# Turning the exponentials' low halves of layer 0 of attention on TensorE, with copies by ScalarE, in place of DMA transposes

## The chip, the core and the metric

The kernel runs on one core of a Trainium2 chip. The metric is the device time of one execution in microseconds (us), the median of several runs. The core has five engines that each work through a queue of their own in program order: TensorE (PE, matmuls and transposes into PSUM), VectorE (DVE), ScalarE (ACT), GpSimd (POOL) and SyncE (SP, which here only issues DMAs). They wait for each other through semaphores that the kernel sets by hand.

## The reference

A stack of four graph layers over 3125 nodes with 256 features and 50000 edges, with a layer norm and a residual after each. The change lies in the second, which is four layers of attention over the edges:

```python
def _agnn_layer(h, src, dst, beta, num_nodes):
    h_norm = h * jax.lax.rsqrt(jnp.sum(h * h, axis=-1, keepdims=True) + EPS)
    cos = jnp.sum(h_norm[src] * h_norm[dst], axis=-1)
    logits = beta * cos
    m = jax.ops.segment_max(logits, dst, num_segments=num_nodes)
    ex = jnp.exp(logits - m[dst])
    denom = jax.ops.segment_sum(ex, dst, num_segments=num_nodes)
    alpha = ex / (denom[dst] + EPS)
    msg = alpha[:, None] * h[src]
    return jax.ops.segment_sum(msg, dst, num_segments=num_nodes)
...
h = feats
for i in range(N_LAYERS):
    h = _agnn_layer(h, src, dst, betas[i], num_nodes)
    h = jax.nn.relu(h)
```

## The kernel before

The kernel computes attention densely. The nodes are padded to 3200 and cut into 25 windows of 128 destinations. For each window there is a row of L, 128 by 3200: the logarithm of how many edges lead from each source to each destination (a very low number where there are none). The logits are the cosines times beta plus that logarithm, so that the exponential of a cell is counted as often as there are edges.

`attention(layer, ...)` builds one of the four layers as a block of five engine programs. A window w goes through them like this:

- **SP** loads the counts of the window (L1057). In layer 0 it first waits until GpSimd has scattered the edges that belong to it (`front_done`, `back_done`). It also stores the logarithms for the later layers (L1067), and issues the DMA transposes of the exponentials' halves (`turn_high`, L1093; `turn_low`, L1098). In its part for w it does: load of w+3, turn_high of w+1, turn_low of w+1, store of w+3.
- **ScalarE** takes the logarithm (`logs`, L1236), after which VectorE masks the row (`mask`, L1345). It takes the exponentials in two shares and copies each to fp16, the high half (`exps`, L1228 and L1231), and squares the finished window (`square`, L1249). In its part for w: square of w-1, logarithm of w+3, exponentials of w+2.
- **PE** does the cosines (`scores`, L1158) in eight chunks of 400 columns, six matmuls each, in banks 0 to 3 in turn, so that chunk c waits until VectorE has taken chunk c-4. Then it mixes (`mix`, L1182): 25 tiles of the turned exponentials by the node features, each high times high, high times low and low times high, in bank 6 or 7. In its part for w: scores of w+2, then mix of w.
- **VectorE** makes the logits from PSUM (`logit`, L1360). Between the first four chunks it computes the low halves of the window before (`low`, L1416: exponential minus its high half, as fp16); before the last two chunks it masks the next window's row. Then it takes the maximum (L1372), whose negative (L1373) releases the exponentials. It scales the mixed window into the node features (`finish`, L1434).
- **GpSimd** in layer 0 goes on scattering the late edges into the counts (L300).

In layer 0 the program is written out window by window, in the later layers it is a loop. `e_low` counts the low halves that are ready, `turned_in` the transposes that have landed (16 each), `mixed` and `done` the mixed and finished windows. k is the window's parity and picks one of two buffers: of the halves (`parts`), of the turned halves (`PT`), and of the mixing banks. At the end of the layer PE, ScalarE and VectorE prepare the next layer's normalised features through banks 0 to 3 (`tail`, `high_pair`, `next_lows`), between the last three mixes.

Of the kernel before, what the change touches and what calls it, by code (L numbers as in the profile page):

```python
# [7 lines left out]
F16 = mybir.dt.float16  # L8
# [5 lines left out]
P = 128  # L14
# [4 lines left out]
W = -(-N // P)  # L19
# [63 lines left out]
def wait_pos(eng, sem, value):  # L83

    if not (isinstance(value, int) and value <= 0):
        eng.wait_ge(sem, value)
# [24 lines left out]
class Program:  # L111
# [809 lines left out]
    def attention(self, layer, T, HS, betas, places, ss):  # L921
# [4 lines left out]
        nc, ps, H = self.nc, self.ps, self.X  # L926
        srcf, spare, home, away = places
        n = f"l{layer}_"
        eps_added, rooted, inverted = (self.sem(n + x) for x in ("eps", "root", "inv"))
        scaled, turned, t_high, t_low = (self.sem(n + x) for x in ("scaled", "turned", "thigh", "tlow"))  # L930
# [12 lines left out]
        max_ready, exp_ready, e_high, e_low = (self.sem(n + x) for x in ("max", "exp", "ehigh", "elow"))  # L943
        turned_in, merged = self.sem(n + "turned_in"), self.sem(n + "merged")
        carry_in = self.sem(n + "carry_in")
        mixed, done, chain = (self.sem(n + x) for x in ("mixed", "done", "chain"))
        with ExitStack() as ctx:
            L = self.sb(ctx, n + "L", [P, 2 if layer else 3, NPAD])
# [75 lines left out]
            def half(h):  # L1024

                return slice(h * NPAD // shares, (h + 1) * NPAD // shares)

            def run(eng, body, count):

                if layer == 0:  # L1030
                    for j in range(count):
                        body(j, j % 2)
                else:
                    for_pairs(eng, body, count)
# [10 lines left out]
            def _(sp):  # L1045
# [38 lines left out]

                def turn_high(w, k):

                    wait_pos(sp, turned_in, 32 * w)
                    sp.sem_inc(sp_tick, 1)
                    wait_pos(sp, mixed, w - 1)
                    sp.sem_inc(sp_tick, 1)  # L1090
                    sp.wait_ge(e_high, shares * (w + 1))
                    sp.sem_inc(sp_tick, 1)
                    sp.dma_start_transpose(PT[0][:, k, :, :], parts[0][:, k, :]).then_inc(turned_in, 16)  # L1093

                def turn_low(w, k):
                    sp.wait_ge(e_low, w + 1)
                    sp.sem_inc(sp_tick, 1)
                    sp.dma_start_transpose(PT[1][:, k, :, :], parts[1][:, k, :]).then_inc(turned_in, 16)  # L1098
# [31 lines left out]
            def _(pe):  # L1130
# [41 lines left out]
                def mix(w, k, turns=()):  # L1172
                    if isinstance(w, int) and w == 0:
                        pe.wait_ge(h_low, HALVES)
                    pe.wait_ge(turned_in, 32 * (w + 1))
                    wait_pos(pe, done, w - 1)
                    for t in range(W):
                        if t == W // 2:
                            for j in turns:
                                tail(j)  # L1180
                        for a, b in ((0, 0), (0, 1), (1, 0)):
                            last = nc.tensor.matmul(ps[:, 6 + k, 0:D], PT[a][:, k, t, :], HS[b][:, t, :],  # L1182
                                                    start=(t, a, b) == (0, 0, 0), stop=(t, a) == (W - 1, 1))
                    last.then_inc(mixed, 1)

                def window_part(w, k, ahead=True, turns=()):
                    first = isinstance(w, int) and w == 0
                    if ahead and not first:
                        scores(w + 2)
                    if layer and (w + 1 < W if isinstance(w, int) else True):  # L1190
                        if first:
                            merge(0, 0)
                        merge(w + 1, 1 - k)
                    mix(w, k, turns)
                    if first:
                        scores(2)

                pe.wait_ge(consts, 2 if layer else 1)
                if layer == 0:
# [1 line left out]
                        head(j)  # L1201
                scores(0)
                scores(1)
                run(pe, window_part, W - 3)
                window_part(W - 3, 0)
                for j in range(len(ahead_pairs))[0:4]:
# [7 lines left out]
            def _(act):  # L1214
# [8 lines left out]
                def exps(w, k):  # L1223
                    act.wait_ge(max_ready, w + 1)
                    wait_pos(act, e_low, w)
                    wait_pos(act, turned_in, 32 * (w - 1))
                    for h in range(shares):
                        nc.scalar.activation(Ex[:, half(h)], L[:, buf(w, k), half(h)], ACT.Exp, bias=neg[:, k:k + 1],  # L1228
                                             accum_out=den_of[:, k, h:h + 1]).then_inc(exp_ready, 1)
                        act.wait_ge(exp_ready, shares * w + h + 1)  # L1230
                        nc.scalar.copy(parts[0][:, k, half(h)], Ex[:, half(h)]).then_inc(e_high, 1)  # L1231
# [13 lines left out]
                def square(w, k):  # L1245

                    act.wait_ge(done, w + 1)
                    wait_pos(act, resquared, w - 1)
                    nc.scalar.activation(square_out[:, k, :], window(H, at(w)), ACT.Square,  # L1249
                                         accum_out=ss[:, bass.ds(at(w), 1)]).then_inc(resquared, 1)  # L1250

                def logs_ahead(w, k):
                    if layer == 0:
# [2 lines left out]

                        nc.scalar.activation(warm[:], floor[:], ACT.Exp).then_inc(warmed, 1)

                def window_part(w, k, ahead=True):
                    if not (isinstance(w, int) and w == 0):  # L1260
                        square(w - 1, 1 - k)
                    if ahead:
                        logs_ahead(w + 3, 1 - k)
                    if isinstance(w, int) and w == 0:
                        totals(0, 0)
                    totals(w + 1, 1 - k)
                    if not ahead and spans:
                        next_norms()
                    exps(w + 2, k)
# [15 lines left out]
                run(act, window_part, W - 3)  # L1285
                window_part(W - 3, 0, ahead=False)
                square(W - 3, 0)
                for j, i in list(enumerate(ahead_pairs))[0:4]:
                    high_pair(act, j, i, 0, next_turned, next_high)
                totals(W - 1, 0)  # L1290
                square(W - 2, 1)
                for j, i in list(enumerate(ahead_pairs))[4:8]:
                    high_pair(act, j, i, 0, next_turned, next_high)
                for j, i in list(enumerate(ahead_pairs))[8:]:
# [44 lines left out]
            def _(dve):  # L1339
# [70 lines left out]
                def low(w, k, part):  # L1410
                    if part * shares % LOWS == 0:
                        dve.wait_ge(e_high, shares * w + part * shares // LOWS + 1)
                    if part == 0:
                        wait_pos(dve, turned_in, 32 * (w - 1))
                    cols = slice(part * NPAD // LOWS, (part + 1) * NPAD // LOWS)
                    ins = nc.vector.tensor_tensor(parts[1][:, k, cols], Ex[:, cols], parts[0][:, k, cols],  # L1416
                                                  ALU.subtract)
                    if part == LOWS - 1:
                        ins.then_inc(e_low, 1)
# [845 lines left out]
```

## Time and profile before

| | |
|---|---|
| median of three runs | 3858.47 us (3851.95 to 3865.24) |
| the profiled execution | 3860.66 us, of it the span of the trace 3858.9 us |
| busy share of the span | PE 85%, DVE 73%, ACT 45%, POOL 62% |
| layer 0 of attention | from about 985 to 1612 us of the span |
| PE's granted clock over the span | 0.938 |

Times in the rows are counted from the span's start. A timeline row has the start, the duration, the engine, the line, the operation with out<-in and shapes, and in brackets how long the engine sat idle in front of it and what ended that. In a row of groups the numbers behind the bar are the busy time and the mean duration in ns, then the idle time in front of them with what ended most of it. PEclk is the share of PE's full clock of 2.4 GHz that was granted; 0.5 is its lower level, 1.2 GHz.

### The profile page before, as it was taken

The page shows a single profiled execution, that of the slowest core. Times are in us where ns is not written, and L with a number is a line of the kernel's source. Part 1 is how long each engine was busy: PE and PEld are TensorE (multiplying, and loading weights), DVE is VectorE, ACT ScalarE, POOL GpSimd, SP SyncE. Part 2 cuts the span into 40 slices and gives each one's busy share as a digit, 9 for nine tenths or more (in the row PEclk, how much of TensorE's full clock was granted, in tenths as well). Part 3 has the DMA queues.
Part 4 walks back from the last instruction along what each step waited for, and adds up shares of the span by engine and source line. Part 5 has one row for each costly group of instructions (what it writes and reads, how often), then busy time and mean ns, then how long its engine had stood idle before and what let it go on. Part 6 is the DMA issues. An engine that isn't in the chain of part 4 may idle for free. (4 is left out here: it accounts for less than half of the span.)

```text
span 3858.9 us, 69319 instructions
## 1 busy us (share of the span) xinstructions
PE 3269.4 (85%) x19240; PEld 2314.1 (60%) x19240; DVE 2825.1 (73%) x6133; ACT 1755.7 (45%) x3275; POOL 2373.4 (62%) x1790
## 2 busy tenths in 40 slices
PE   2898988987388776889998999988999797788877
PEld 1555555556255454667776677766777555566653
DVE  8677777754576675789897889878988565666664
ACT  1677777774455555533434343443333222222224
POOL 2577777776788885155655555555555525777770
PEclk9899999998699888989999999999999899999997
DMA  9833333343698997699997999979999815556551
GB/s 348 265 75 80 76 76 76 76 74 20 166 214 184 228 227 185 164 216 231 231 232 155 216 227 237 226 147 211 232 232 231 174 43 140 157 159 161 158 150 35
DMA packets 1200277, 649.66 MB, mean 168 GB/s; under 512 B 965330, under 2 KB 1160316, under 8 KB 1198524
## 3 DMA queue, kind: packets, MB, share of 16 engines
q1 hardware_dynamic: 1018188, 490.13, 52.6%
q0 software_dynamic: 164816, 130.66, 19.8%
q10 hardware_dynamic: 17056, 26.51, 2.0%
q8 instruction: 71, 1.16, 0.1%
q14 instruction: 146, 1.20, 0.1%
HBM read 371.18 MB, written 112.08 MB: 125 GB/s over the span
## 5 line engine op out<-in xcount | busy, mean ns | idle before, releaser
L1318 POOL DMA_INDIRECT sums<-l_total,l_place x450 | 746.3, 1658 | 616.8 <-issue 293.7
L1158 PE MATMUL ps<-Thi 128*128 128x400 f16 x1600 | 553.7, 346 | 191.1 <-DVE l_L L1360 177.1
L1182 PE MATMUL ps<-Hhi,l_PThi 128*128 128x256 f16 x2500 | 685.1, 274 | 10.6 <-DMA l_PTlo<-l_elo 10.6
L1182 PE MATMUL ps<-Hlo,l_PThi 128*128 128x256 f16 x2500 | 685.0, 274 | 0.0
L1182 PE MATMUL ps<-Hhi,l_PTlo 128*128 128x256 f16 x2500 | 684.8, 274 | 0.0
L535 PE MATMUL ps<-prod,oh 128*128 128x512 f32 x880 | 507.6, 660 | 80.9 <-ACT prod L480 59.2
L405 POOL DMA_INDIRECT rows<-in_x_blocks,rec x440 | 424.1, 964 | 229.0 <-issue 128.0
L300 POOL DMA_INDIRECT counts<-times,cell x280 | 503.5, 1798 | 92.7 <-issue 90.9
L1158 PE MATMUL ps<-Tlo,Thi 128*128 128x400 f16 x1600 | 552.4, 345 | 0.0
L1158 PE MATMUL ps<-Thi,Tlo 128*128 128x400 f16 x1600 | 551.0, 344 | 0.0
L1360 DVE SCALAR_TENSOR_TENSOR l_L<-ps,betas,l_L 128x400 f32<-128x400 f32 x800 | 478.4, 626 | 94.2 <-PE ps L1158 58.5
L1228 ACT ACTIVATE l_E<-l_L,l_neg 128x3200 f32<-128x3200 f32 (+1 forms) x125 | 303.6, 2429 | 471.4 <-DVE l_neg L1373 471.4
L1879 POOL DMA_INDIRECT h_rows<-rows,h_sd x440 | 416.5, 947 | 140.0 <-issue 114.3
L480 ACT ACTIVATE prod<-rows,ra 128x128 f32<-128x128 f32 x1320 | 427.8, 388 | 0.0
L1416 DVE TENSOR_TENSOR l_elo<-l_E,l_ehi 128x800 f16<-128x800 f32 x400 | 390.3, 982 | 30.8 <-ACT l_ehi L1231 30.6
L1158 PEld LDWEIGHTS ps<-Thi 128*128 (+1 forms) x1600 | 161.0, 101 | 341.9 <-DVE l_L L1360 181.9
L1372 DVE TENSOR_REDUCE l_mx<-l_L 128x1 f32<-128x3200 f32 x100 | 348.6, 3486 | 3.3
L1907 PE MATMUL ps<-h_msg,h_oh 128*128 128x256 f32 x880 | 254.8, 414 | 110.9 <-ACT h_msg L1920 107.6
L1920 ACT ACTIVATE h_msg<-h_pre 128x512 f32<-128x512 f32 x220 | 138.5, 630 | 422.7 <-DVE h_pre L1957 420.3
L537 PEld LDWEIGHTS ps<-prod,oh 128*128 128x128 f32 x880 | 177.9, 202 | 231.1 <-issue 231.1
L1231 ACT CAST l_ehi<-l_E 128x3200 f16<-128x3200 f32 (+1 forms) x125 | 290.7, 2325 | 3.9
L476 ACT ACTIVATE prod<-rows,ra 128x256 f32<-128x256 f32 x440 | 218.9, 498 | 126.6 <-DMA rows<-in_x_blocks,rec 94.1
(244 smaller groups left out, 5760.2 us busy)
## 6 DMA issues: line engine op xcount, KB each, us to landing
l_L<-counts SPq DMA_DIRECT2D x100, 1600.0 KB
counts<-l_L SPq DMA_DIRECT2D x25, 1600.0 KB, 6.8
l_ids<-in_ids SPq DMA_DIRECT2D x75, 384.0 KB
h_attr<-in_attr SPq DMA_DIRECT2D x220, 128.0 KB
counts<-zeros ACTq DMA_DIRECT2D x13, 1600.0 KB, 18.0
counts<-zeros SPq DMA_DIRECT2D x12, 1600.0 KB, 27.3
l_attr<-in_attr SPq DMA_DIRECT2D x75, 192.0 KB
sums<-l_total,l_place POOLq DMA_INDIRECT x450
```

Source lines behind the costliest of these rows:

```text
L300: pool.indirect_dma_start(out=self.io["counts"], out_offset=bass.IndirectOffsetOnAxis(ap=self.cell[:, t:t + 1], axis=0), in_=self.times[:, ...
L405: pool.indirect_dma_start(out=rows[:, k, q, :], out_offset=None, in_=io["x_blocks"], in_offset=bass.IndirectOffsetOnAxis(ap=rec[:, k, q, 0 ...
L480: last_op = nc.scalar.activation(prod[:, r, D + (m - 1) * P:D + m * P].rearrange("p (c i) -> p c i", c=2), both, ACT.Copy, scale=ra[:, b % ...
L535: nc.tensor.matmul(out[:, 0:512], oh[:, r, :], prod[:, r, 0:512], start=q == 0, stop=q == 1)
L1158: last = nc.tensor.matmul(ps[:, c % 4, 0:SC], T[a][:, t, q], T[b][:, t, cols], start=(t, a, b) == (0, 0, 0), stop=(t, a) == (1, 1))
L1182: last = nc.tensor.matmul(ps[:, 6 + k, 0:D], PT[a][:, k, t, :], HS[b][:, t, :], start=(t, a, b) == (0, 0, 0), stop=(t, a) == (W - 1, 1))
L1228: nc.scalar.activation(Ex[:, half(h)], L[:, buf(w, k), half(h)], ACT.Exp, bias=neg[:, k:k + 1], accum_out=den_of[:, k, h:h + 1]).then_inc( ...
L1318: pool.indirect_dma_start(out=self.io["sums"], out_offset=bass.IndirectOffsetOnAxis(ap=place[:, k, q:q + 1], axis=0), in_=total[:, k, q, : ...
L1360: nc.vector.scalar_tensor_tensor(row, ps[:, c % 4, 0:SC], betas[:, layer:layer + 1], row, ALU.mult, ALU.add).then_inc(logits, 1)
L1372: t.link(dve, nc.vector.tensor_reduce(mx[:, k:k + 1], L[:, buf(w, k), :], AX.X, ALU.max))
L1416: ins = nc.vector.tensor_tensor(parts[1][:, k, cols], Ex[:, cols], parts[0][:, k, cols], ALU.subtract)
L1879: pool.indirect_dma_start(out=rows[:, k, q, :], out_offset=None, in_=io["rows3"], in_offset=bass.IndirectOffsetOnAxis(ap=sd[:, k, q, 0:1], ...
```

## The change

In layer 0 alone, SP's `turn_low` does nothing more, and `turned_in` counts 16 a window (`landing`). PE gets `turn_lows`: 25 transposes of 128x128, fp16, into PSUM, in groups of 8, 8, 8 and 1 tiles. Groups 0 and 1 go to banks 4 and 5, group 2 to the window's mixing bank, and group 3 to bank 4 again, which therefore first waits until group 0 has been copied. ScalarE gets `move_lows`: four copies from these banks into the turned low halves. `mix` waits for all four. PE does `turn_lows` of w+1 behind the mix of w, ScalarE does `move_lows` of w behind the square of w-1.

```diff
+        landing = 32 if layer else 16
...
+            def low_group(k, g):
+
+                bank = (4, 5, 6 + k, 4)[g]
+                tiles = slice(8 * g, min(8 * g + 8, W))
+                return ps[:, bank, :].bitcast(F16)[:, 0:(tiles.stop - tiles.start) * P], tiles
...
                 def turn_low(w, k):
+                    if layer == 0:
+                        return
...
-                    pe.wait_ge(turned_in, 32 * (w + 1))
+                    pe.wait_ge(turned_in, landing * (w + 1))
+                    if layer == 0:
+                        pe.wait_ge(low_moved, 4 * (w + 1))
...
+                def turn_lows(w, k):
+
+                    pe.wait_ge(e_low, w + 1)
+                    wait_pos(pe, done, w - 1)
+                    for g in range(4):
+                        if g == 3:
+                            pe.wait_ge(low_moved, 4 * w + 1)
+                        elif w:
+                            pe.wait_ge(low_moved, 4 * w)
+                        out, tiles = low_group(k, g)
+                        for x, t in enumerate(range(tiles.start, tiles.stop)):
+                            last = nc.tensor.transpose(out[:, x * P:(x + 1) * P], parts[1][:, k, t * P:(t + 1) * P],
+                                                       self.ident16[:])
+                        last.then_inc(low_turned, 1)
...
                     mix(w, k, turns)
                     if first:
                         scores(2)
+                    if layer == 0 and w + 1 < W:
+                        turn_lows(w + 1, 1 - k)
...
                 scores(0)
                 scores(1)
+                if layer == 0:
+                    pe.wait_ge(t_low, len(late))
+                    turn_lows(0, 0)
...
+                def move_lows(w, k):
+
+                    if layer:
+                        return
+                    wait_pos(act, mixed, w - 1)
+                    for g in range(4):
+                        act.wait_ge(low_turned, 4 * w + g + 1)
+                        out, tiles = low_group(k, g)
+                        nc.scalar.copy(PT[1][:, k, tiles, :].rearrange("p t q -> p (t q)"), out).then_inc(low_moved, 1)
+
                 def window_part(w, k, ahead=True):
                     if not (isinstance(w, int) and w == 0):
                         square(w - 1, 1 - k)
+                    move_lows(w, k)
                     if ahead:
                         logs_ahead(w + 3, 1 - k)
...
                 window_part(W - 3, 0, ahead=False)
                 square(W - 3, 0)
+                move_lows(W - 2, 1)
...
                 square(W - 2, 1)
+                move_lows(W - 1, 0)
```

PE's queue, where the mix of a window in the middle of layer 0 ends and the scores three windows on begin. Before (Thi and Tlo are the halves of the normalised features, Hhi and Hlo those of the features, l_PThi and l_PTlo the turned exponentials):

```order
L1182 MATMUL ps<-Hlo,l_PThi 128x256
L1182 MATMUL ps<-Hhi,l_PTlo 128x256
L1158 MATMUL ps<-Thi 128x400 [waits a_once]
L1158 MATMUL ps<-Tlo,Thi 128x400
L1158 MATMUL ps<-Thi,Tlo 128x400
```

And now, with the waits (a_own and a_once are the names that an earlier stage gave to the semaphores which count the low halves and the logits here; l_elo is the low halves):

```order
L1194 MATMUL ps<-Hlo,l_PThi 128x256
L1194 MATMUL ps<-Hhi,l_PTlo 128x256
L1209 MATMUL ps<-ident,l_elo 128x128 [waits l0_low_moved,l0_done,a_own]
L1209 MATMUL ps<-ident,l_elo 128x128 x7
L1209 MATMUL ps<-ident,l_elo 128x128 [waits l0_low_moved]
L1209 MATMUL ps<-ident,l_elo 128x128 x7
L1209 MATMUL ps<-ident,l_elo 128x128 [waits l0_low_moved]
L1209 MATMUL ps<-ident,l_elo 128x128 x7
L1209 MATMUL ps<-ident,l_elo 128x128 [waits l0_low_moved]
L1168 MATMUL ps<-Thi 128x400 [waits a_once]
L1168 MATMUL ps<-Tlo,Thi 128x400
```

Between the mix and the scores stand 25 transposes, and the last of them waits for a copy by ScalarE.

ScalarE's queue over the same stretch, from one window's exponentials to the next's. Before (a_kept, a_own, a_spotted, a_keys and a_rows_in6 are again names of an earlier stage):

```order
L1228 ACTIVATE l_E,l_den_of<-l_L,l_neg 128x1600
L1231 CAST l_ehi<-l_E 128x1600 [waits a_keys]
L1249 ACTIVATE l_square_out,squares<-X 128x256 [waits a_rad,l0_done]
L1236 ACT_TABLE_LOAD
L1236 ACTIVATE l_L<-l_L,l_floor 128x3200 [waits a_rows_in6]
```

And now:

```order
L1260 ACTIVATE l_E,l_den_of<-l_L,l_neg 128x1600
L1263 CAST l_ehi<-l_E 128x1600 [waits a_keys]
L1281 ACTIVATE l_square_out,squares<-X 128x256 [waits a_rad,l0_done]
L1299 COPY l_PTlo<-ps 128x1024 [waits l0_low_turned,l0_mixed]
L1299 COPY l_PTlo<-ps 128x1024 [waits l0_low_turned] x2
L1299 COPY l_PTlo<-ps 128x128 [waits l0_low_turned]
L1268 ACT_TABLE_LOAD
L1268 ACTIVATE l_L<-l_L,l_floor 128x3200 [waits a_rows_in6]
```

The four copies stand behind the exponentials and the square and ahead of the logarithm.

## Rows read from the trace of the kernel before

**Rows 1.** Groups of instructions in layer 0 of attention, 985 to 1612 us:

```profile
L300 POOL DMA_INDIRECT counts<-times,cell x242 | 443.8, 1834 | 80.5 <-issue 78.7 <-DMA counts<-times,cell 1.8
L1182 PE MATMUL ps<-Hhi,l_PThi 128*128 128x256 f16 x625 | 171.2, 274 | 8.0 <-DMA l_PTlo<-l_elo 8.0
L1360 DVE SCALAR_TENSOR_TENSOR l_L<-ps,betas,l_L 128x400 f32<-128x400 f32 x200 | 121.2, 627 | 43.9 <-DMA counts<-l_L 32.1 <-PE ps L1158 11.8
L1345 DVE SCALAR_TENSOR_TENSOR l_L<-l_L 128x3200 f32<-128x3200 f32 x25 | 87.3, 3492 | 127.3 <-ACT l_L L1236 127.3
```

**Rows 2.** Timeline of ScalarE, an undisturbed window:

```profile
1312.62 1.63 ACT L1228 ACTIVATE l_E<-l_L,l_neg 128x1600 f32<-128x1600 f32 x1 [6.84 <-DVE l_neg L1373]
...
1319.50 1.28 ACT L1236 ACT_TABLE_LOAD   x1
```

**Rows 3.** Timeline of VectorE around the same window:

```profile
1304.29 3.49 DVE L1345 SCALAR_TENSOR_TENSOR l_L<-l_L 128x3200 f32<-128x3200 f32 x1 [1.06 <-ACT l_L L1236]
...
1315.83 0.63 DVE L1360 SCALAR_TENSOR_TENSOR l_L<-ps,betas,l_L 128x400 f32<-128x400 f32 x1 [2.27 <-DMA counts<-l_L]
...
1323.80 3.49 DVE L1345 SCALAR_TENSOR_TENSOR l_L<-l_L 128x3200 f32<-128x3200 f32 x1 [1.02 <-ACT l_L L1236]
```

**Rows 4.** Timeline of SP, the load of window 11's counts:

```profile
1254.86 0.39 SPq L1057 DMA_DIRECT2D l_L<-counts  x1
```

**Rows 5.** Timeline of PE, fp32 transposes at the end of layer 0:

```profile
1588.48 1.91 PE L1000 MATMUL ps<-ident,l_L 128*128 128x128 f32 x16
```

**Rows 6.** Groups of ScalarE over the whole span, copies from PSUM:

```profile
L831 ACT COPY turn<-ps 128x640 f32<-128x640 f32 x25 | 17.1, 686 | 18.6 <-PE ps L803 18.5
...
L2120 ACT COPY hT<-ps 128x128 f32<-128x128 f32 x2 | 0.4, 268 | 0.0
```

**Rows 7.** Timeline of PE, scores behind two idle times of different length:

```profile
1411.34 0.51 PE L1158 MATMUL ps<-Thi 128*128 128x400 f16 x1 [4.98 <-DVE l_L L1360]
...
1412.98 0.54 PE L1158 MATMUL ps<-Thi,Tlo 128*128 128x400 f16 x1
...
1414.98 0.54 PE L1158 MATMUL ps<-Thi,Tlo 128*128 128x400 f16 x1
...
1316.52 0.34 PE L1158 MATMUL ps<-Thi 128*128 128x400 f16 x1 [1.78 <-DVE l_L L1360]
```

**Rows 8.** Busy time by stretch: PE, PEld, DVE, ACT, POOL; then PEclk, DMA share, GB/s:

```profile
1411.60:1415.70 4.10, 4.10 (x14) 1.78 (x13) 3.80 (x5) 4.05 (x7) 3.49 (x3) 0.52 1.03 234
1302.40:1310.60 8.20, 8.20 (x77) 7.36 (x76) 7.10 (x6) 3.35 (x3) 7.29 (x4) 1.00 1.20 204
```

**Rows 9.** Timeline of VectorE, logits of window 2, their mask and maximum:

```profile
1064.68 0.63 DVE L1360 SCALAR_TENSOR_TENSOR l_L<-ps,betas,l_L 128x400 f32<-128x400 f32 x1 [8.86 <-PE ps L1158]
...
1071.55 3.48 DVE L1345 SCALAR_TENSOR_TENSOR l_L<-l_L 128x3200 f32<-128x3200 f32 x1
...
1076.14 3.49 DVE L1372 TENSOR_REDUCE l_mx<-l_L 128x1 f32<-128x3200 f32 x1
```

**Rows 10.** Timeline of ScalarE: exponentials' end (window 1), starts (2, 3, 10, 20, 23, 24):

```profile
1061.87 1.28 ACT L1236 ACT_TABLE_LOAD   x1
...
1079.85 1.63 ACT L1228 ACTIVATE l_E<-l_L,l_neg 128x1600 f32<-128x1600 f32 x1 [10.53 <-DVE l_neg L1373]
...
1099.35 1.63 ACT L1228 ACTIVATE l_E<-l_L,l_neg 128x1600 f32<-128x1600 f32 x1 [6.84 <-DVE l_neg L1373]
...
1273.61 1.63 ACT L1228 ACTIVATE l_E<-l_L,l_neg 128x1600 f32<-128x1600 f32 x1 [6.84 <-DVE l_neg L1373]
...
1512.67 1.63 ACT L1228 ACTIVATE l_E<-l_L,l_neg 128x1600 f32<-128x1600 f32 x1 [6.84 <-DVE l_neg L1373]
...
1571.17 1.63 ACT L1228 ACTIVATE l_E<-l_L,l_neg 128x1600 f32<-128x1600 f32 x1 [6.84 <-DVE l_neg L1373]
...
1586.05 1.63 ACT L1228 ACTIVATE l_E<-l_L,l_neg 128x1600 f32<-128x1600 f32 x1 [1.75 <-DVE l_neg L1373]
```

**Rows 11.** Timeline of VectorE, the last finish of the layer:

```profile
1611.43 0.48 DVE L1434 TENSOR_SCALAR X<-ps,l_rden 128x256 f32<-128x256 f32 x1 [2.78 <-PE ps L1182]
```

More of the change, by code:

```diff
@@ L945, in attention @@
         carry_in = self.sem(n + "carry_in")
+        low_turned, low_moved = self.sem(n + "low_turned"), self.sem(n + "low_moved")
+        landing = 32 if layer else 16
         mixed, done, chain = (self.sem(n + x) for x in ("mixed", "done", "chain"))
@@ L1085, in turn_high @@
                 def turn_high(w, k):
-                    wait_pos(sp, turned_in, 32 * w)
+                    wait_pos(sp, turned_in, landing * w)
                     sp.sem_inc(sp_tick, 1)
@@ L1225, in exps @@
                     wait_pos(act, e_low, w)
-                    wait_pos(act, turned_in, 32 * (w - 1))
+                    wait_pos(act, turned_in, landing * (w - 1))
                     for h in range(shares):
@@ L1412, in low @@
                         dve.wait_ge(e_high, shares * w + part * shares // LOWS + 1)
-                    if part == 0:
+                    if part == 0 and layer:
                         wait_pos(dve, turned_in, 32 * (w - 1))
+                    elif part == 0:
+                        wait_pos(dve, low_turned, 4 * (w - 1))
                     cols = slice(part * NPAD // LOWS, (part + 1) * NPAD // LOWS)
```

## The prediction

> **What bounds the kernel now.** I looked first at where layer 0 of attention stands in the span (from 985 to 1612 us) and at its groups of instructions [rows 1]. Two things are to be seen there. The work that the change removes holds up almost nobody: the only idle time that ends with the landing of the low halves' transposes is 8.0 us of PE's, in front of the mixing matmuls. And the engine with long waits for a neighbour is VectorE: 127.3 us in front of the mask, until ScalarE's logarithm is done, and 32.1 us in front of the first logit chunk of a window, until the store of the logarithms has landed.
>
> The timelines of ScalarE and VectorE in an undisturbed window [rows 2, 3] show the ring behind the 127.3 us. ScalarE begins the exponentials of a window at 1312.62 and is through with them and the square of a finished window at 1319.50, when the table load for the next logarithm starts; that logarithm releases VectorE's mask (at 1304.29 after 1.06 us of idle time), then come two logit chunks, the maximum and the next exponentials. From one mask to the next, 1304.29 to 1323.80, it is 19.5 us. The store's landing (VectorE idle 2.27 us until 1315.83) lies inside this ring beside the exponentials, and VectorE begins the next window's chunk 3.2 us after the exponentials began: the two engines work on two windows at once. PE has room: it does chunks 0 to 3 of the next window ahead.
>
> Some windows are longer, because the counts come late from GpSimd, whose 242 scatters fill 443.8 us of this stage [rows 1]: SP could issue the load for window 11 only at 1254.86 [rows 4]. These hold-ups are tied to GpSimd's own times and not to the ring.
>
> **The change, part by part.** *Removed:* 25 DMA transposes (one a window). They stand on SP's queue ahead of the store, so the store issues a little earlier; no more than the 32.1 us of VectorE and the 8.0 us of PE can go with them, and only where these are what is late.
>
> *Added on PE:* 25 transposes a window. Sixteen fp32 ones of the same 128x128 shape took 1.91 us [rows 5], 0.12 us each; fp16 ones I take at no more than that and at no less than half. The 24 of groups 0 to 2 are then 1.4 to 2.9 us. The Trainium skill's page "TensorE: Matmul & The Clock Gate", Part 4 (PE-mode transpose), has about 275 ns for one in a kernel. By it the 24 would take 6.6 us, which the wait below would just still hide, and only the last two windows would grow, by some 4 us together, to 3948 for the sum below; no row here has it.
>
> *Added on ScalarE:* three copies of 1024 columns and one of 128 from PSUM. A copy of 640 columns took 686 ns and one of 128 took 268 [rows 6], so 0.82 ns a column: 1024 columns come to 1.0 us, and a window's four to 3.3 us. That is fp32; with fp16 in PSUM I have no row, so I bound one copy from half to twice, 0.5 to 2.0 us.
>
> *Added waits, which decide.* The copies stand behind the exponentials and the square and ahead of the logarithm. Alone that lengthens the ring from 19.5 to 22.8 us. But group 3 uses bank 4 again, which group 0 had, so PE waits inside turn_lows(w+1) until ScalarE has copied group 0 of w+1, and ScalarE comes to this only after the exponentials of w+2. Behind that wait PE's queue holds all chunks of scores(w+3), and VectorE's logits wait for these. So the logits of w+3, which now begin 3.2 us after the exponentials of w+2 began, will begin only when these have ended. The overlap of the two engines goes, and the new ring is a chain through three engines:
>
> Exponentials and square take 6.88 [rows 2], the copy of group 0 takes 1.0, the hand-over to PE and the one transpose of group 3 take 0.2.
>
> Then comes the first score chunk, and PE has idled by then: the last chunk of a window is done at about 18.5, mixing takes 8.2 [rows 8] and ends at 26.7, or 0.6 after the next exponentials began, the transposes are done at 3.5, and group 0's copy ends at 7.9: about 4 us. After 4.98 us of idle time PE's matmuls are slow [rows 7]: the sixth starts 1.64 after the first and lasts 0.54, in a stretch whose granted clock is 0.52 [rows 8], the 1.2 GHz level. That is 2.2, and 2.3 with 0.1 for the hand-over.
>
> The second chunk is late too: the twelfth matmul starts 3.64 after the first [rows 7], so its logit starts at 4.3, where VectorE would be ready at 2.3 + 1.44 (a logit with a part of the low halves: 1064.68 to 1071.55 is four such pairs and two logits of 0.55 [rows 9]). That is 0.5 more.
>
> From the first logit to the maximum, with the mask in it and no wait in front, it is 11.46 (1064.68 to 1076.14 [rows 9]). The mask's logarithm is ready in time: copies, table load and logarithm end at 6.9 + 3.3 + 1.3 + 3.0 = 14.5 after the exponentials' start, and the mask is reached at 17.8. From the maximum to the exponentials it is 3.71 (1076.14 [rows 9] to 1079.85 [rows 10]).
>
> The sum, 6.88 + 1.0 + 0.2 + 2.3 + 0.5 + 11.46 + 3.71, is 26.1 us a window. The wait for the store, the loads on SP and the high halves' transposes all lie far inside it.
>
> *Start.* Exponentials of window 1 end at 1061.87 [rows 10], as now. Then 3.4 for four copies and the hand-over; mix(0), which waits for all four, 8.2 at the full clock [rows 8] and 2 more because PE idled in front of it; one chunk 1.3 (half of the slow one's 2.2, and hand-overs); 11.46 and 3.71. Exponentials of window 2 start at 1091.9, not 1079.85; of window 3 at 1118.0, not 1099.35 [rows 10].
>
> *Middle.* Twenty windows of 26.1 bring window 23 to 1640.0 against 1571.17: 68.8 late. Does GpSimd hold up any? Windows 10 and 20 start their exponentials now at 1273.61 and 1512.67 after late counts; in the forecast at 1300.7 and 1561.7. The counts are there by then, and GpSimd's hold-ups (on average 22.9 us a window from 10 to 23 with them) are covered by the longer ring.
>
> *End.* No mask stands among window 24's logits, 3.4 less (the row at 1071.55 [rows 9]): 22.7, so 1662.7 against 1586.05, 76.7 late. From there to the last finish it takes 25.4 now (1611.43 [rows 11]). Then: exponentials and square 6.9, four copies 3.3, mix(23) 8.2, finish and square about 1, four copies 3.3, mix(24) 8.2 with eight fp32 transposes 1.0, and 0.7 for hand-overs: 32.6, so 7.2 more. The stage ends 84 us later; nothing behind it changes.
>
> The profiled execution took 3860.66 us (span 3858.9); 3860.7 + 84 = 3944.7. The median of the runs is 2.2 lower. I predict 3944.
>
> **The rivals.**
> *Full clock.* If PE's clock stays up in front of the first chunk, as after 1.78 us of idle time (next matmul 0.34 us, [rows 7]), 1.0 and 0.5 go: 24.6 a window, 22 windows, 33 us less: 3911. It needs the transposes to last until nearly 6 us after the exponentials' start; at 0.12 us each they don't. Chance 0.10.
>
> *Only the copies count.* PE's wait at group 3 turns out to be short, because ScalarE finds its copies early. The ring is 22.8 us, and GpSimd's late counts hide much: window 20 stays at 1512.67, three windows of 3.3 more follow, then 3 and the end's 7: about 20 us, 3881. Against it: on ScalarE the copies of w+1 stand behind exps(w+2) in program order, and these need scores that PE does earlier, so there is no way past. Chance 0.06.
>
> *Faster.* The DMA transposes might be what really holds the windows, through the one queue on which loads and stores stand behind them. Then the removal takes away the 32.1 and the 8.0 us and puts the copies into the 6.84 us that ScalarE idles a window [rows 2]: 3820. The point from which it decides: scores(w+3) must start within 3.2 us of the exponentials, as now, so group 0 must be copied before them. The order says the opposite. The Trainium skill's page "VectorE: DVE Perf Modes", section "The three transpose paths", speaks for this side: 390 ns for a 128x128 transpose on TensorE, 1309 ns through DMA; by it 25 of them would be 23 us a window cheaper. The trace gives nobody who waits for those microseconds, but for the 8.0 us. Chance 0.04.
>
> *Copies dearer.* With 2.0 us a copy of 1024 columns, only group 0's lies on the ring (the logarithm would be ready at 17.8, the mask is reached at 18.8): 22 us, and 6 at the end: 3973. If the slow clock also reaches the third chunk, 0.7 a window or 15 us more: 3988. Chance of either 0.11.
>
> **How the numbers follow.** The forecast has 0.66. It and the two cases with the same ring (0.10 below, 0.11 above) hold 0.87; their range is 3900 (full clock with copies at half their price) to 3988. Left out are 3881, 3820 and 0.03 for what I have missed. About 0.3%, 12 us, is what a measurement of this kernel can tell from no change. Slower by more are the forecast, full clock, dearer copies and most of the case of the copies alone (0.05 of its 0.06): 0.92. Within: the rest of it and what I have missed, 0.04. Faster: 0.04.
>
> **What would show it.** In the profile after: VectorE's first logit of a window idle for PE and no longer for the store, some 10 us after the exponentials' start; maxima 26 us apart from window 3 on, without the long gaps at 10 and 20; on PE an idle time of about 4 us in front of scores in each window, after the transpose with ScalarE's copy as releaser, and a granted clock near 0.5 in the chunk behind it; no idle time of ScalarE for counts. Maxima 24.6 apart say full clock; 22.8 with the gaps at 10 and 20, only the copies. Wrong altogether it would be if logits went on starting within 4 us of the exponentials.

## The result and the profile after

The changed kernel takes 3944.15 us (median of four runs, 3941.27 to 3944.81), the kernel before 3861.84 us in the runs beside it: a ratio of 1.0211 with a 95% interval of 1.0191 to 1.0232, 82 us slower. The profiled execution took 3941.27 us, its span is 3939.5 us, 80.6 more than before. Layer 0 of attention, whose last finish started at 1611.43 [rows 11], has it at 1690.68; what comes behind it takes 2248.8 us of the span, 2247.5 before.

The groups of layer 0 after the change (985 to 1696 us; the columns as in [rows 1]):

```profile
L300 POOL DMA_INDIRECT counts<-times,cell x244 | 428.6, 1757 | 77.9 <-issue 76.7 <-DMA counts<-times,cell 1.2
...
L1405 DVE SCALAR_TENSOR_TENSOR l_L<-ps,betas,l_L 128x400 f32<-128x400 f32 x200 | 121.5, 629 | 227.9 <-PE ps L1168 227.6
...
L1390 DVE SCALAR_TENSOR_TENSOR l_L<-l_L 128x3200 f32<-128x3200 f32 x25 | 87.1, 3483 | 22.1 <-ACT l_L L1268 22.1
...
L1209 PE MATMUL ps<-ident,l_elo 128*128 128x128 f16 x625 | 44.7, 222 | 154.6 <-ACT l_PTlo L1299 154.6
...
L1168 PE MATMUL ps<-Thi 128*128 128x400 f16 x404 | 156.9, 388 | 40.3 <-DVE l_L L1405 37.7 <-POOL l_attr L1347 2.5
```

VectorE's two waits have changed places. The mask waits 22.1 us for the logarithm, not 127.3, and the logits wait 227.6 us for PE, where it was 11.8 for PE and 32.1 for the store [rows 1]. PE waits 154.6 us in front of transposes, for ScalarE's copies. In front of the scores it waits 37.7 us for VectorE's logits, where it was 153.6 in the same stage before. So most of PE's waiting has moved from VectorE to ScalarE, and VectorE's logits now wait behind it.

The copies by shape, in the same stretch:

```profile
L1299 ACT COPY l_PTlo<-ps 128x1024 f16<-128x1024 f16 x75 | 70.5, 1009 | 0.0
...
L1299 ACT COPY l_PTlo<-ps 128x128 f16<-128x128 f16 x25 | 7.2, 286 | 0.0
```

One window of the new ring, first on ScalarE, from one exponentials' start to the next but one (1300.98, 1326.41 and 1352.29):

```profile
1300.98 1.63 ACT L1260 ACTIVATE l_E<-l_L,l_neg 128x1600 f32<-128x1600 f32 x1 [10.34 <-DVE l_neg L1418]
...
1307.35 0.41 ACT L1281 ACTIVATE l_square_out<-X 128x256 f32<-128x256 f32 x1
...
1307.76 2.99 ACT L1299 COPY l_PTlo<-ps 128x1024 f16<-128x1024 f16 x4
1310.76 1.28 ACT L1268 ACT_TABLE_LOAD   x1
...
1326.41 1.63 ACT L1260 ACTIVATE l_E<-l_L,l_neg 128x1600 f32<-128x1600 f32 x1 [9.88 <-DVE l_neg L1418]
...
1352.29 1.63 ACT L1260 ACTIVATE l_E<-l_L,l_neg 128x1600 f32<-128x1600 f32 x1 [10.33 <-DVE l_neg L1418]
```

then on PE, behind the mix, for this window and the one after it:

```profile
1301.75 1.50 PE L1209 MATMUL ps<-ident,l_elo 128*128 128x128 f16 x24
1308.80 0.29 PE L1209 MATMUL ps<-ident,l_elo 128*128 128x128 f16 x1 [5.55 <-ACT l_PTlo L1299]
1308.88 0.54 PE L1168 MATMUL ps<-Thi 128*128 128x400 f16 x1
...
1310.55 0.54 PE L1168 MATMUL ps<-Thi,Tlo 128*128 128x400 f16 x1
...
1311.87 0.33 PE L1168 MATMUL ps<-Thi 128*128 128x400 f16 x1
...
1334.23 0.29 PE L1209 MATMUL ps<-ident,l_elo 128*128 128x128 f16 x1 [6.07 <-ACT l_PTlo L1299]
1334.31 0.54 PE L1168 MATMUL ps<-Thi 128*128 128x400 f16 x1
...
1336.97 0.54 PE L1168 MATMUL ps<-Thi,Tlo 128*128 128x400 f16 x1
```

and on VectorE:

```profile
1311.23 0.63 DVE L1405 SCALAR_TENSOR_TENSOR l_L<-ps,betas,l_L 128x400 f32<-128x400 f32 x1 [8.72 <-PE ps L1168]
...
1318.09 3.48 DVE L1390 SCALAR_TENSOR_TENSOR l_L<-l_L 128x3200 f32<-128x3200 f32 x1
...
1322.70 3.49 DVE L1417 TENSOR_REDUCE l_mx<-l_L 128x1 f32<-128x3200 f32 x1
```

PE ends its 24 transposes 2.3 us after the exponentials began and then stands still for 5.55 us. Group 0's copy starts when the square is done, at 6.78, and 1.04 later PE does the last transpose and the scores. Their first logit starts at 1311.23, 10.25 after the exponentials, where it was 3.2 [rows 2, 3]. From there on nothing waits: 11.47 to the maximum and 3.71 to the next exponentials, 25.43 in all. The next window takes 25.88, and so on in turn, 25.76 on average from window 3 to window 23 (1120.39 to 1635.49, shown below).

The granted clock in the first stretch of scores of these two windows (columns as in [rows 8]):

```profile
1308.90:1312.00 3.10, 3.10 (x11) 1.44 (x12) 0.77 (x2) 3.08 (x4) 2.65 (x2) 0.52 1.12 209
1334.30:1339.30 5.00, 5.00 (x17) 2.33 (x18) 2.28 (x4) 4.97 (x5) 4.17 (x3) 0.51 1.09 161
```

And where the windows 2, 3, 23 and 24 start their exponentials, against 1079.85, 1099.35, 1571.17 and 1586.05 [rows 10], with SP's load of window 11's counts, before at 1254.86 [rows 4]:

```profile
1094.50 1.63 ACT L1260 ACTIVATE l_E<-l_L,l_neg 128x1600 f32<-128x1600 f32 x1 [21.95 <-DVE l_neg L1418]
...
1120.39 1.63 ACT L1260 ACTIVATE l_E<-l_L,l_neg 128x1600 f32<-128x1600 f32 x1 [10.34 <-DVE l_neg L1418]
...
1635.49 1.63 ACT L1260 ACTIVATE l_E<-l_L,l_neg 128x1600 f32<-128x1600 f32 x1 [10.34 <-DVE l_neg L1418]
...
1657.58 1.63 ACT L1260 ACTIVATE l_E<-l_L,l_neg 128x1600 f32<-128x1600 f32 x1 [1.75 <-DVE l_neg L1418]
```

```profile
1272.90 0.38 SPq L1065 DMA_DIRECT2D l_L<-counts  x1
```

From window 2 on, GpSimd no longer holds up any window: the gaps between exponentials all lie between 25.4 and 26.4 us up to window 23, and the load for window 11 now waits for the ring, 18 us after the time at which GpSimd allowed it before.

### The profile page after: what moved, and what is told of

It is laid out like the page before. It is cut to its first block and busy times, and to the rows that moved or that the text cites. A ratio compares the mean times of both kernels' runs of the same rounds, so it can differ in the third digit from the quotient of the medians.

```text
span 3939.5 us, 70668 instructions
## 1 busy us (share of the span) xinstructions
PE 3316.2 (84%) x19865; PEld 2359.4 (60%) x19865; DVE 2822.6 (72%) x6133; ACT 1830.0 (46%) x3375; POOL 2353.1 (60%) x1790
## 5 line engine op out<-in xcount | busy, mean ns | idle before, releaser
L300 POOL DMA_INDIRECT counts<-times,cell x280 | 485.2, 1733 | 89.5 <-issue 88.2
L1463 DVE TENSOR_TENSOR l_elo<-l_E,l_ehi 128x800 f16<-128x800 f32 x400 | 390.9, 983 | 20.5 <-ACT l_ehi L1263 20.1
```

What stands on the lines that cost most here:

```text
L300: pool.indirect_dma_start(out=self.io["counts"], out_offset=bass.IndirectOffsetOnAxis(ap=self.cell[:, t:t + 1], axis=0), in_=self.times[:, ...
```

## The experiments

Theory A is the prediction's: PE's wait for group 0's copy closes a ring through ScalarE, PE and VectorE. Rival B puts all of it down to the 3.0 us of copies that ScalarE has to do ahead of the logarithm. The copies behind the logarithm, the two doubled copies and the busy PE are one execution each; the other kernels are medians of 6 to 12. Times of single executions are compared by the end of layer 0 where a few us matter: what follows the layer took 2239 to 2255 us from kernel to kernel, though none of these touches it.

**Group 3 in a place of its own.** The wait for the copy becomes a wait for the finished window whose bank is used.

```diff
-                bank = (4, 5, 6 + k, 4)[g]
+                bank = (4, 5, 6 + k, 7 - k)[g]
+                at0 = 512 if g == 3 else 0
...
-                            pe.wait_ge(low_moved, 4 * w + 1)
+                            wait_pos(pe, done, w)
```

> One part undone: group 3 goes into the idle half of the other mixing bank and waits only for that bank's finished window, not for ScalarE's copy of group 0. Theory A (PE's wait for that copy closes a ring through ScalarE, PE and VectorE, 25.8 us a window): PE starts the next scores right behind the mix, logits start again about 3 us after the exponentials, and the ring is the old one plus the copies, 19.5 + 3.0 = 22.5 us a window; GpSimd's late counts hide some of that, so about 20 us over the kernel before, near 3880. Rival B (the 3.0 us of copies that ScalarE has to do more, ahead of the logarithm, are the whole cause): nothing changes, 25 to 26 us a window and 3940 to 3945.

Measured: 3880.78 us, a ratio of 1.0055 (1.0032 to 1.0078) to the kernel before. VectorE's first logit and its mask in a window whose exponentials started at 1292.87, then ScalarE's exponentials of windows 18, 19 and 20 (the last is held up by GpSimd's counts):

```profile
1295.38 0.64 DVE L1406 SCALAR_TENSOR_TENSOR l_L<-ps,betas,l_L 128x400 f32<-128x400 f32 x1 [1.57 <-PE ps L1169]
...
1306.93 3.49 DVE L1391 SCALAR_TENSOR_TENSOR l_L<-l_L 128x3200 f32<-128x3200 f32 x1 [4.01 <-ACT l_L L1269]
```

```profile
1455.79 1.63 ACT L1261 ACTIVATE l_E<-l_L,l_neg 128x1600 f32<-128x1600 f32 x1 [6.84 <-DVE l_neg L1419]
...
1478.18 1.63 ACT L1261 ACTIVATE l_E<-l_L,l_neg 128x1600 f32<-128x1600 f32 x1 [6.84 <-DVE l_neg L1419]
...
1518.70 1.63 ACT L1261 ACTIVATE l_E<-l_L,l_neg 128x1600 f32<-128x1600 f32 x1 [6.84 <-DVE l_neg L1419]
```

The logits start 2.5 us after the exponentials again, and the mask waits for ScalarE's logarithm again. The ring is 1478.18 - 1455.79 = 22.4 us, as A has it without PE's wait for ScalarE. GpSimd's hold-up at window 20 is back (40.5 us behind window 19); window 10 comes 22.55 behind window 9, so nearly nothing is left of the hold-up there. The 63 us between the medians of this kernel and the changed one (58 between the ends of layer 0 in their traces) are the price of one wait in front of one transpose. B's 3940 to 3945 is out; what B names, 3.0 us of copies on ScalarE, is left as 2.9 us a window and 24 us in all. Of the 21 us by which layer 0 ends later here than in the kernel before, 6 are counts that GpSimd delivers later (the table at the end of this section).

**The copies behind the logarithm.**

```diff
-                    move_lows(w, k)
                     if ahead:
                         logs_ahead(w + 3, 1 - k)
+                    move_lows(w, k)
```

> One size changed: on ScalarE the four copies stand behind the logarithm, its two table loads and the small exponential, ahead of the next exponentials, where ScalarE idles. Theory A: the copy of group 0 releases PE's scores, so it comes 1.28 + 2.96 + 1.28 + 0.2 = 5.7 us later and each window grows from 25.8 to about 31.5 us; 22 windows, about +125 us, near 4067. Rival B: the logarithm no longer waits for the copies, the ring goes back to 19.5 to 20 us and the time to 3880 or less.

Measured: 4068.97 us, one execution. The exponentials of windows 3 and 23, and the first logit of a window:

```profile
1125.11 1.63 ACT L1260 ACTIVATE l_E<-l_L,l_neg 128x1600 f32<-128x1600 f32 x1 [16.12 <-DVE l_neg L1418]
...
1756.42 1.63 ACT L1260 ACTIVATE l_E<-l_L,l_neg 128x1600 f32<-128x1600 f32 x1 [16.13 <-DVE l_neg L1418]
```

```profile
1329.89 0.63 DVE L1405 SCALAR_TENSOR_TENSOR l_L<-ps,betas,l_L 128x400 f32<-128x400 f32 x1 [15.09 <-PE ps L1168]
```

The ring is (1756.42 - 1125.11) / 20 = 31.57 us, 5.8 more than in the changed kernel, as A has it. Freeing the logarithm from the copies, which by B is the cure, costs 125 us. What matters is when group 0 is copied, not how much ScalarE has to do ahead of the mask.

**One copy doubled, on the ring and off it.** A second copy of the same columns goes to a buffer `again`; in the first kernel for group 0 (shown), in the second for groups 1 and 2.

```diff
                     for g in range(4):
                         act.wait_ge(low_turned, 4 * w + g + 1)
                         out, tiles = low_group(k, g)
+                        if g in (0,):
+                            nc.scalar.copy(again[:, g % 2, 0:(tiles.stop - tiles.start) * P], out)
```

> One cost doubled: group 0's 1024 columns are copied twice (the first time to a place of their own). Theory A: this copy lies on the ring, +0.9 to 1.0 us in each of some 24 windows, +22 to 25 us, about 3967. Rival B expects the same, so this run is read beside the next one. A theory C, by which the copies are hidden altogether: no change.

> One cost doubled: groups 1 and 2 are each copied twice, 1.7 to 2.0 us more on ScalarE a window, while group 0's copy stays as it is. Theory A: they lie beside the score chunks, and the mask's logarithm is still ready before the mask is reached, so 25.8 us a window and no more than 5 us over the changed kernel in all (from the last two windows, where mixing waits for all four). Rival B: +1.7 to 2.0 us a window, about +42 us, near 3986.

Measured: 3962.66 us with group 0's copy doubled, 3934.57 us with the other two. Exponentials of windows 3 and 23 in the first, then in the second:

```profile
1122.08 1.63 ACT L1261 ACTIVATE l_E<-l_L,l_neg 128x1600 f32<-128x1600 f32 x1 [9.95 <-DVE l_neg L1421]
...
1660.75 1.63 ACT L1261 ACTIVATE l_E<-l_L,l_neg 128x1600 f32<-128x1600 f32 x1 [10.33 <-DVE l_neg L1421]
```

```profile
1117.92 1.63 ACT L1261 ACTIVATE l_E<-l_L,l_neg 128x1600 f32<-128x1600 f32 x1 [8.22 <-DVE l_neg L1421]
...
1632.25 1.63 ACT L1261 ACTIVATE l_E<-l_L,l_neg 128x1600 f32<-128x1600 f32 x1 [8.50 <-DVE l_neg L1421]
```

That is 26.93 and 25.72 us a window, against 25.76. The 1.0 us copy costs 1.2 us a window where PE waits for it (where the other 0.2 comes from was not tried), and twice as much copying costs nothing right behind it. Layer 0 ends at 1718.10 in the first and at 1691.66 in the second, 27 and 1 us later than in the changed kernel; that the second's execution is 6.7 us shorter than the changed kernel's profiled one (3941.27) comes from what follows the layer. B falls here too.

**PE kept busy in the wait.** Forty-eight matmuls into bank 0, which is free by then, fill most of the wait.

```diff
                         if g == 3:
+                            if 0 < w < W - 2:
+                                pe.wait_ge(logits, NSC * (w + 2) - 3)
+                                for _ in range(48):
+                                    nc.tensor.matmul(ps[:, 0, 0:D], HS[0][:, 0, 0:P], HS[0][:, 0, :], start=True, stop=True)
                             pe.wait_ge(low_moved, 4 * w + 1)
```

> One suspected cost taken away: while PE waits for the copy of group 0 it does 48 matmuls of 256 columns (about 5.2 us) into a score bank that is free, so that it hardly idles in front of the scores. Theory A with its clock term: the first chunk then runs at the 2.4 GHz level, its logit begins some 1.0 us earlier and the second chunk is in time, so 24.4 to 24.7 us a window instead of 25.8, 22 windows, about 27 us less than the changed kernel, near 3917. Rival (the slow first chunk is the hand-over from ScalarE or the bank, not the clock): 25.8 us a window, 3940 to 3945.

Measured: 3908.33 us. PE around the end of a wait, then the exponentials of windows 3 and 23:

```profile
1288.53 5.40 PE L1207 MATMUL ps<-Hhi 128*128 128x256 f16 x48
1295.21 0.23 PE L1213 MATMUL ps<-ident,l_elo 128*128 128x128 f16 x1 [1.27 <-ACT l_PTlo L1303]
1295.27 0.33 PE L1168 MATMUL ps<-Thi 128*128 128x400 f16 x1
...
1296.12 0.33 PE L1168 MATMUL ps<-Thi,Tlo 128*128 128x400 f16 x1
```

```profile
1116.70 1.63 ACT L1264 ACTIVATE l_E<-l_L,l_neg 128x1600 f32<-128x1600 f32 x1 [9.87 <-DVE l_neg L1422]
...
1604.37 1.63 ACT L1264 ACTIVATE l_E<-l_L,l_neg 128x1600 f32<-128x1600 f32 x1 [8.84 <-DVE l_neg L1422]
```

Behind 1.27 us of idle time the matmuls last 0.33 us, not 0.54, and the sixth starts 0.85 after the first. The ring is 24.38 us, every window alike from window 3 to 23, and layer 0 ends 34 us earlier than in the changed kernel: 27.4 us of it in these twenty windows, the rest at the start and the end of the layer, so somewhat more than the 27 in all that were expected. So 1.4 of the 25.8 us were the clock, where the prediction had 1.5.

**The same work in another order.** PE turns groups 0 to 2 of the next window ahead of a mix and group 3 behind it; ScalarE copies groups 0 to 2 behind the logarithm and only group 3 ahead of it.

```diff
+                    split = layer == 0 and 0 < w < W - 2
+                    if split:
+                        turn_lows(w + 1, 1 - k, range(3))
                     mix(w, k, turns)
...
+                    if split:
+                        turn_lows(w + 1, 1 - k, range(3, 4))
...
-                    move_lows(w, k)
+                    if layer == 0:
+                        move_lows(w, k, range(3, 4) if w else range(4))
                     if ahead:
                         logs_ahead(w + 3, 1 - k)
+                    if layer == 0:
+                        move_lows(w + 1, 1 - k, range(3))
```

> The same work in another order: PE turns groups 0 to 2 of the next window ahead of a mix and group 3 behind it, and ScalarE copies groups 0 to 2 behind the logarithm, where it idles, and only group 3's 128 columns ahead of it. Theory A: no engine waits for the turn any more, logits start about 3 us after the exponentials, the ring is the old one plus one small copy, 19.5 + 0.3 = 19.8 us, with GpSimd's late counts as before: 3855 to 3870. Rival (25 transposes and 3.0 us of copies a window are too much beside the rest, wherever they stand): 22 us a window or more, 3880 and above. The faster rival of the prediction (the DMA transposes were what held the windows): 3820 to 3840.

Measured: 3865.43 us, a ratio of 1.0016 (1.0005 to 1.0027) to the kernel before, whose median in these runs is 3861.76. ScalarE's large copies and the idle time left behind them, then windows 20 and 21:

```profile
1286.04 2.82 ACT L1308 COPY l_PTlo<-ps 128x1024 f16<-128x1024 f16 x3
1292.97 1.63 ACT L1269 ACTIVATE l_E<-l_L,l_neg 128x1600 f32<-128x1600 f32 x1 [4.11 <-DVE l_neg L1430]
...
1517.09 1.63 ACT L1269 ACTIVATE l_E<-l_L,l_neg 128x1600 f32<-128x1600 f32 x1 [4.11 <-DVE l_neg L1430]
...
1536.74 1.63 ACT L1269 ACTIVATE l_E<-l_L,l_neg 128x1600 f32<-128x1600 f32 x1 [4.11 <-DVE l_neg L1430]
```

The ring is 19.65 us. The same transposes and copies that cost 82 us in one order cost about 4 in another (2 to 10 by the interval): they fit into time in which ScalarE waited anyway, of which 4.11 us a window are left. The execution whose trace is read here took 3874.18 us, 9 more than the median. The faster rival of the prediction, 3820 to 3840 for this kernel, is out.

**The square behind the logarithm as well.**

```diff
+                    if layer == 0:
+                        if ahead:
+                            logs(w + 3, 1 - k)
+                        move_lows(w, k, range(3, 4) if w else range(4))
+                        if ahead:
+                            warm_up(w + 3)
                     if not (isinstance(w, int) and w == 0):
                         square(w - 1, 1 - k)
...
```

> The run before it (turns ahead of the mix) with one more move: on ScalarE the square of a finished window (0.5 us) and the copy of group 3 stand behind the logarithm instead of ahead of it. Theory A: the ring through ScalarE's logarithm loses 0.5 + 0.3 us, to 19.0 us a window in the some 16 windows that GpSimd's counts don't hold up, so 8 to 13 us less than the run before it. Rival (the ring isn't what holds these windows, the store's landing or PE is): no change against it.

Measured: 3865.70 us, 1.0019 (1.0005 to 1.0032): no change against the run before it, so this expectation missed. The ring itself did get shorter, to 19.1 us in the undisturbed windows of its trace, but the table at the end of this section shows that most windows' rings don't reach the end of the layer.

**The removal alone.** The kernel before without its low transposes in layer 0.

```diff
                 def turn_low(w, k):
+                    if layer == 0:
+                        return
...
-                            last = nc.tensor.matmul(ps[:, 6 + k, 0:D], PT[a][:, k, t, :], HS[b][:, t, :],
+                            last = nc.tensor.matmul(ps[:, 6 + k, 0:D], PT[a if layer else 0][:, k, t, :], HS[b][:, t, :],
```

> The removal alone, from the kernel before: layer 0's low halves aren't turned at all, and mixing reads the turned high halves in their place, so the low halves are left out of layer 0's result. Theory A: next to nobody waited for these transposes, so at most 10 us less than before. The faster rival of the prediction: the waits for the store and for the low halves go, 30 to 40 us less, near 3820.

Measured: 3856.34 us, a ratio of 0.9982 (0.9966 to 0.9998): 5 us less, between 1 and 13 by the interval. VectorE's group of logits shows where (985 to 1610 us):

```profile
L1363 DVE SCALAR_TENSOR_TENSOR l_L<-ps,betas,l_L 128x400 f32<-128x400 f32 x200 | 121.3, 628 | 26.3 <-DMA counts<-l_L 17.7 <-PE ps L1161 8.6
```

The wait for the store went from 32.1 [rows 1] to 17.7 us, and the time hardly followed. These transposes held up next to nobody; these few us are all that could have been won by taking them off the DMA queue for nothing.

**The one gain that the ring points to**, the square behind the logarithm on the kernel before:

```diff
+                    if layer == 0 and w:
+                        square(w - 1, 1 - k)
```

(behind `logs_ahead`, and not ahead of it in layer 0.)

> The one gain that the ring points to, on the kernel before with its DMA transposes: on ScalarE the square of a finished window (0.5 us) stands behind the logarithm instead of ahead of it. Theory A: the ring becomes 19.0 us a window where GpSimd's counts don't hold it up; only what follows the last hold-up (windows 20 to 24) reaches the end of the stage, so 2 to 3 us less there and at most 8 in all, 3850 to 3858. Rival: windows are held by the store's landing as soon as the ring gets shorter, no change.

Measured: 3854.87 us, a ratio of 0.9992 (0.9983 to 1.0002): inside what was expected, but not to be told from no change.

Why rings of 19.1, 19.65 and 19.5 us give nearly the same time is read from window 21's counts. VectorE masks window 21's row before the last two chunks of window 20, so window 20's exponentials wait for these counts. In each of these kernels SP's load for them, which waits for GpSimd, and the exponentials of window 20 lie about 19 us apart. Here is the load in the kernel with the other order, then load and exponentials in the one with the square behind it, and in the last:

```profile
1498.29 0.38 SPq L1065 DMA_DIRECT2D l_L<-counts  x1
```

```profile
1492.04 0.38 SPq L1065 DMA_DIRECT2D l_L<-counts  x1
...
1511.01 1.63 ACT L1269 ACTIVATE l_E<-l_L,l_neg 128x1600 f32<-128x1600 f32 x1 [3.56 <-DVE l_neg L1434]
```

```profile
1492.28 0.39 SPq L1057 DMA_DIRECT2D l_L<-counts  x1
...
1511.15 1.63 ACT L1228 ACTIVATE l_E<-l_L,l_neg 128x1600 f32<-128x1600 f32 x1 [6.44 <-DVE l_neg L1375]
```

| kernel | load of window 21's counts | exponentials of window 20 | last finish of layer 0 | between the last two |
|---|---|---|---|---|
| before | 1493.41 | 1512.67 | 1611.43 | 98.8 |
| group 3 in its own place | 1499.51 | 1518.70 | 1632.33 | 113.6 |
| other order | 1498.29 | 1517.09 | 1622.26 | 105.2 |
| other order, square behind | 1492.04 | 1511.01 | 1613.96 | 103.0 |
| removal alone | 1491.85 | 1511.10 | 1607.84 | 96.7 |
| before, square behind | 1492.28 | 1511.15 | 1608.62 | 97.5 |
| changed kernel | 1530.39 | 1558.17 | 1690.68 | 132.5 |

In the first six the exponentials of window 20 start when GpSimd's counts allow it, and only the four windows behind count. In the changed kernel they are 27.8 us behind the load: its ring is so long that GpSimd holds nothing up, and all of its 25.8 us a window are seen.

## Why the prediction was right, and where its terms were off

3944 was forecast and 3944.15 measured, but the agreement is better than the steps are.

*What decides.* That PE's wait for bank 4 takes away the overlap of two engines, and that a chain through ScalarE, PE and VectorE takes the place of the old ring, is shown by three runs: without the wait the ring is 22.4 us, with a later copy 31.57, with a dearer first copy 26.93, while dearer copies behind it cost nothing. Of the 82 us, 63 go with the wait (3944 to 3881), and of the rest all but about 4 with the order in which PE turns and ScalarE copies (3881 to 3865).

*The ring's terms.* Forecast 6.88 + 1.0 + 0.2 + 2.3 + 0.5 + 11.46 + 3.71 = 26.1. Measured at 1300.98: 6.78, 1.04 and 0.08, 2.35, 0, 11.47, 3.71, which is 25.43. The term that was off is the second chunk's lateness: 0.5 in every window by the prediction, nothing in one window and 0.45 in the next by the trace. The matmuls are slow for nine instructions at 1308.88 and for some fifteen at 1334.31, where the prediction took twelve or more for all. Over twenty windows that is 515.1 us and not 522.

*PE's idle time* was put at about 4 us and is 5.55 and 6.07, since 24 fp16 transposes took 1.50 us, the low end of the prediction's 1.4 to 2.9. It changes nothing in the sum, as the first chunk ran at the 1.2 GHz level (granted clock 0.52), as forecast. The Trainium skill's page "TensorE: Matmul & The Clock Gate", Part 4 (PE-mode transpose), has about 275 ns for a bf16 transpose of this shape in one kernel. As the duration of one, the trace is near it (222 ns on average); but in a row the transposes overlap, so 24 of them took 1.50 us and not the 6.6 that the prediction worked out from the page.

*The copies* were priced from fp32 rows at 1.0 us for 1024 columns; fp16 ones took 1.009. Back to back four took 2.99, not 3.3, as each begins before the one ahead is quite done.

*Start and end.* From the exponentials of window 1 to those of window 2 it was 37.1 us (forecast 36.5; PE, after 14.21 us of idle time, was slow for longer in mix(0)); from those of window 24 to the last finish 33.1 (forecast 32.6).

*The sum.* From the exponentials of window 1 to the last finish 639.9 was forecast and 633.3 measured, where it was 556.0 before: the growth is 77.2 and not 84, for the middle's twenty windows were 6.9 too long and the small misses at the start and the end nearly cancel. The span grew by 80.6, as the layer began 2.0 us later and its successors took 1.3 longer, which no term of the forecast covers; and the medians differ by 82.3. The last step of the sum slips too: 3944.7 less the 2.2 that the prediction takes off for the median is 3942.5, not 3944. And the median of the kernel before was 3858.47 when the forecast was made and is 3861.84 with a fourth run. That forecast and measurement agree within 0.2 us is luck; what the runs bear out is a growth of about 80 us, and where it comes from.

*The hold-ups.* That GpSimd's late counts would be covered came true: the gaps of 43.8 and 42.3 us at windows 10 and 20 are 25.9 and 25.6, and ScalarE's waits for counts in layer 0, 104.0 us before, are 20.1, in one wait at its start.

*The rivals.* Only the copies count: 3881 was its price and 3880.78 came out once PE's wait was undone, so the mechanism was there, under the other one. The close agreement is in part luck here too: the rival priced 20 us over the kernel before, and it is 24. Full clock: forced, it is worth 1.4 us a window, but it does not come by itself. Faster: by the Trainium skill's page "VectorE: DVE Perf Modes", section "The three transpose paths", a 128x128 bf16 transpose takes 390 ns on TensorE and 1309 ns through DMA. The trace agrees on which is cheaper, not on the sizes: 24 on TensorE took 1.50 us together, and the 25 of window 0, in one DMA transpose of the kernel before, had landed 6.1 us after its issue (1047.23 to 1053.37). But what they replaced was worth some 5 us here, as hardly anyone waited for it.

## What to carry to other kernels

Before work moves from a DMA queue onto engines, ask who waits for the DMA; here it was next to nobody. When a buffer is used twice within one step, the second use puts another engine's queue into yours: look at what stands in that queue ahead of the release, and at what stands behind the wait in your own. And where two stages take turns at being late, a shorter ring shows only in the windows behind the last hold-up.

## What was not expected

PE's clock came back after different times in turn, window by window: behind 5.55 us of idle time it was slow for 3.1 us of scores, behind 6.07 us for 5.0, both at a granted clock of 0.51 to 0.52. What sets this was not tried.

GpSimd's scatters ended at 1489.9 us in the changed kernel and at 1509.3 before, with a mean of 1757 ns each and not 1834. In the kernel with the longest ring (31.57 us) they ended at 1478.0 with 1746 ns. But the ring's length does not order them: with group 3 in its own place (22.4 us) the mean is 1878 ns, and with PE kept busy (24.38 us) 1886, both more than before (19.5 us). What sets their speed was not tried.
